# Self-attention in a decoder kernel: projections without padding, maxima in pairs of heads, reciprocals spread by DMA

### What does this kernel compute?

```python
for l in range(4):                                   # decoder, 16 heads of 16 features
    q, k, v = split(rmsnorm(x, n1[l]) @ Wqkv[l].T + bqkv[l])
    q, k = apply_rope(heads(q), cos, sin), apply_rope(heads(k), cos, sin)
    x = x + merge(softmax(q @ k.T * 0.25 + causal) @ heads(v)) @ Wo[l].T + bo[l]
    x = x + cross_attention(x, memory)
    x = x + silu(h3 @ Wg[l].T) * (h3 @ Wu[l].T) @ Wd[l].T
...
q, k, v = heads(layernorm(x) @ w_qkv + b_qkv)         # the later self-attention
x = x + merge(softmax(q @ k.T / 4) @ v) @ w_out + b_out
```

### What does the change do?

A new function, `wide_attention`, with its own plan, `wide_plan`, takes the place of `attention` for the two self-attentions; cross-attention and the mixture keep the old one. Features are ordered by dimension and then head, without padding, so that one projection of 128 columns serves eight heads (two groups). POOL does the rotation (with a copy of the rows swapped by DMA) and splits q and k in three bf16 parts; DMAs bring them into the slots of the first products ("hi") and the stacks ("stack"). The products for the maxima are issued two heads at a time; the causal mask of these is added by DVE within the reduction, while that of the transposed scores remains a product on PE. The maxima are split, transposed in one product and brought into the stack by DMA ("shift"). Denominators go out by DMA ("den"), are inverted on DVE, go to DRAM and come back spread over the partitions; POOL multiplies. The weights of the gate and up products are loaded during the third normalisation, not during self-attention.

In the diff, ("hi", g) and ("stack", g) are DMA jobs for group g, and `slots` are the places after each score unit of group g where other jobs are put. Its core is:

```diff
-                elif what in ("qf", "kf"):
-
-                    base = (what[0],) + job[1:]
-                    take(pe, job)
-                    consumed(pe, base)
-                    m = pe.matmul(bank(job)[:, :], K.fold, T.turned[:, turns[base] % 2, :], start=True, stop=True)
-                    give(m, job)
...
+def wide_plan(G, steps, diag):
+    n = len(steps)
+    lead = [("p", 0, x, h) for x in "kq" for h in range(NH)]
+    lead += [("swap", 0, x) for x in "kq"] + [("v", 0, i) for i in range(TB // 2)]
+    chain = lambda m: [("c", m, x, h, k) for ks in (range(4), range(4, 7)) for x in "kq" for h in range(NH) for k in ks]
+    lead += chain(0)[0:16] + [("hi", 0)] + chain(0)[16:] + [("stack", 0), ("hi", 1)]
+    lead += [("m", 0, x, a) for x in range(len(diag)) if diag[x][0] < 4 for a in range(2)] + [("split", 0, 0), ("t", 0, 0), ("shift", 0, 0)]
+    plan = list(lead)
+    late, waiting = [], []
+    for g in range(G):
+        m = g // 2
+        slots = [[] for _ in range(2 * n)]
+        def spread(jobs, first, room):
+            for k, job in enumerate(jobs):
+                slots[min(2 * n - 1, first + k * room // max(1, len(jobs)))].append(job)
+        if g == 0:
+            spread([("m", 0, x, a) for x in range(len(diag)) if diag[x][0] >= 4 for a in range(2)]
+                   + [("split", 0, 1), ("t", 0, 1), ("shift", 0, 1)], 0, 2 * sum(h == 0 for h, _, _ in steps))
+        if g + 1 < G:
+            slots[0 if g else 1].append(("stack", g + 1))
+        if g % 2 == 0 and m + 1 < G // 2:
+            spread([("p", m + 1, x, h) for x in "kq" for h in range(NH)] + [("swap", m + 1, x) for x in "kq"], 0, 6)
+            spread(chain(m + 1), 4, 2 * n - 4)
+        if g % 2 == 1 and g + 1 < G:
+            slots[0].append(("hi", g + 1))
+            slots[2].append(("hi", g + 2))
+        if g % 4 == 2 and g + 2 < G:
+            spread([("v", g // 4 + 1, i) for i in range(TB // 2)], 8, 8)
+        if g % 4 == 0 and g:
+            spread([("y", g // 4 - 1, i) for i in range(TB // 2)], 18, 6)
+        if g + 1 < G:
+            first = 0 if g else 2 * sum(h == 0 for h, _, _ in steps)
+            spread([("m", g + 1, x, a) for x in range(len(diag)) for a in range(2)], first, int(0.94 * (2 * n - first)))
+            slots[2 * n - 1] += [("split", g + 1, 0), ("t", g + 1, 0), ("shift", g + 1, 0)]
+        k = 0
+        for s, (h, i, _) in enumerate(steps):
+            for a in range(2):
+                plan.append(("S", g, s, a))
+                plan += slots[k]
+                k += 1
+                if waiting and waiting[0][0] <= 0:
+                    plan.append(waiting.pop(0)[1])
+                waiting = [(c - 1, job) for c, job in waiting]
+            plan += late
+            if late and late[-1][0] == "o":
+                _, gg, hh = late[-1]
+                plan.append(("den", gg, hh))
+                waiting += [(5, ("r", gg, hh)), (5, ("store", gg, hh)), (8, ("bcast", gg, hh)), (11, ("z", gg, hh))]
+            late = [("PV", g, s)]
+            if s == n - 1 or steps[s + 1][0] != h:
+                late.append(("o", g, h))
+    plan += late
+    plan += [job for _, job in waiting]
+    plan += [(x, G - 1, NH - 1) for x in ("den", "r", "store", "bcast", "z")]
+    plan += [("y", G // 4 - 1, i) for i in range(TB // 2)]
+    return plan
...
+def wide_attention(nc, tag, T, K, rope, tokens, w, causal, scale, out_rows, loads=()):
...
+                elif what == "m":
+                    i, p, cols, _ = pieces[job[2]]
+                    if job[2] == 0 and job[3] == 0:
+                        pe.wait_ge(hi_in[g % 2], 16 * 8 * (g // 2 + 1))
+                    for u in range(2):
+                        take(pe, job + (u,))
+                    for u in range(2):
+                        rows = slice(32 * (2 * job[3] + u), 32 * (2 * job[3] + u) + HD)
+                        ins = pe.matmul(bank(job + (u,))[:, 0:cols], T.hi[rows, g % 2, 0, i * P:(i + 1) * P],
+                                        T.hi[rows, g % 2, 1, p * HALF:p * HALF + cols], start=True, stop=True)
+                        give(ins, job + (u,))
+                elif what == "t":
+                    i0, i1 = span(*job[1:])
+                    take(pe, job)
+                    pe.wait_ge(s["shift_made"], splits[job[1:]])
+                    give(pe.matmul(bank(job)[0:12 * (i1 - i0), 0:P], T.shift12[:, 0:12 * (i1 - i0)], K.ident_bf,
+                                   start=True, stop=True), job)
+                elif what == "S":
+                    st, a = job[2:]
+                    h, i, c0 = steps[st]
+                    if st == 0 and a == 0:
+                        pe.wait_ge(stacked[g % 2], 16 * 12 * (g // 2 + 1))
+                        pe.wait_ge(s["cleared"], 3)
+                    if a == 0 and i == 0 and h < shift_parts(g):
+                        sem, count = shift_in(g, h)
+                        pe.wait_ge(sem, count)
+                    unit = 2 * (g * n_steps + st) + a
+                    if unit >= 2:
+                        pe.wait_ge(s["exp_done"], unit - 1)
+                    for u in range(2):
+                        j = 2 * a + u
+                        diag = causal and i * P >= h * HALF
+                        ins = pe.matmul(T.scores[:, unit % 2, u, c0:HALF], T.stack_k[0:ROWS, g % 2, j, i * P:(i + 1) * P],
+                                        T.stack_q[0:ROWS, g % 2, j, h * HALF + c0:(h + 1) * HALF], start=True, stop=not diag)
+                        if diag:
+                            ins = pe.matmul(T.scores[:, unit % 2, u, c0:c0 + P], K.ident_bf, K.mask_k, start=False, stop=True)
+                    ins.then_inc(s["scores_full"], 1)
...
+                        if diag:
+                            ins = dve.tensor_tensor_reduce(bank(job + (u,))[:, 0:cols], bank(job + (u,))[:, 0:cols],
+                                                           K.mask_wide[:, HALF - cols:HALF], -1.0, 3e38, ALU.add, ALU.min, to)
+                        else:
+                            ins = dve.tensor_reduce(to, bank(job + (u,))[:, 0:cols], AX.X, ALU.max, negate=True)
+                        release(ins, job + (u,))
...
+                    if two < i1:
+                        both = T.maxima_wide[:, 0, :, two:i1]
+                        t.add(dve.tensor_tensor(both, both, T.maxima_wide[:, 1, :, two:i1], ALU.min)); t.wait()
+                    t.add(dve.tensor_copy(at(0), rest)); t.wait()
+                    t.add(dve.tensor_tensor(rest, rest, at(0), ALU.subtract)); t.wait()
+                    t.add(dve.tensor_copy(at(1), rest)); t.wait()
+                    t.add(dve.tensor_tensor(rest, rest, at(1), ALU.subtract)); t.wait()
+                    dve.tensor_copy(at(2), rest).then_inc(s["shift_made"], 1)
+                elif what == "r":
+                    h = job[2]
+                    dve.wait_ge(den_in[h], 16 * (g + 1))
+                    if g:
+                        dve.wait_ge(stored[h], 16 * g)
+                    dve.reciprocal(T.inverse[:, h, :], T.den[:, h, :]).then_inc(s["inverse"], 1)
...
+                elif what == "hi":
+                    m, gp = g // 2, g % 2
+                    sync.wait_ge(s["chain"], max(links[("c", m, x, h, 3)] for x in "kq" for h in range(NH)) + 1)
+                    if g >= 2:
+                        sync.wait_ge(s["shift_made"], splits[(g - 2, shift_parts(g - 2) - 1)])
+                    for x in "qk":
+                        for j in range(4):
+                            sync.dma_start(T.hi[32 * j:32 * j + HD, gp, X[x], :],
+                                           T.parts[64 * gp + j:64 * (gp + 1):4, X[x], 0, :]).then_inc(hi_in[gp], 16)
+                elif what == "stack":
+                    m, gp = g // 2, g % 2
+                    sync.wait_ge(s["chain"], max(links[("c", m, x, h, 6)] for x in "kq" for h in range(NH)) + 1)
+                    if g >= 2:
+                        sync.wait_ge(s["scores_full"], (g - 1) * 2 * n_steps)
+                    for term, parts in enumerate(TERMS):
+                        for x, stack in (("q", T.stack_q), ("k", T.stack_k)):
+                            part = parts[0 if x == "q" else 1]
+                            sync.dma_start(stack[term * HD:(term + 1) * HD, gp, :, :],
+                                           T.parts[64 * gp:64 * (gp + 1), X[x], part, :]).then_inc(stacked[gp], 16)
+                elif what == "shift":
+                    part = job[2]
+                    i0, i1 = span(g, part)
+                    n = i1 - i0
+                    consumed(sync, ("t", g, part))
+                    if part:
+                        sync.wait_ge(*shift_in(0, 0))
+                    for k in range(3):
+                        for j in range(0, 4, 1 if g == 0 else 4):
+                            heads = 1 if g == 0 else 4
+                            sync.dma_start(T.stack_q[ROWS - 3 + k:ROWS - 2 + k, g % 2, j:j + heads, i0 * P:i1 * P],
```

(66 more changed lines are left out.)

460 lines of the change are left out of this document (327 added, 133 removed).

### What does the profiler show before the change?

How to read it: one execution, slowest core, us unless ns; L and a number is a source line. 1 busy time by engine, 2 the same in 40 slices (tenths; PEclk the granted TensorE clock), 3 DMA queues, 4 the chain that set the end, 5 groups by cost and what they waited for, 6 DMA issues and landing times. The chain is left out here.

```text
span 6172.5 us, 62250 instructions
## 1 busy us (share of the span) xinstructions
PE 5174.9 (84%) x22788; PEld 2617.3 (42%) x22790; DVE 2541.5 (41%) x5632; ACT 1788.1 (29%) x2773; POOL 434.9 (7%) x450
## 2 busy tenths in 40 slices
PE   1589989989988889998988998889488799978688
PEld 0334345543444553444554343455254323235344
DVE  1555522245542225553223554221446576622223
ACT  0133432124333212333311334321011154533110
POOL 0110000011100001010001100000000100000000
PEclk9689889989988898998988898889789799989656
DMA  1111100011100001110001111000100110000000
GB/s 35 66 23 29 24 7 1 18 39 25 24 19 7 18 1 49 25 24 16 1 18 32 26 27 22 7 1 18 43 0 0 28 29 22 22 15 1 34 0 14
DMA packets 79962, 125.07 MB, mean 20 GB/s; under 512 B 35701, under 2 KB 41605, under 8 KB 75237
## 3 DMA queue, kind: packets, MB, share of 16 engines
q1 hardware_dynamic: 75332, 113.31, 7.0%
q10 hardware_dynamic: 4322, 7.74, 0.4%
HBM read 50.73 MB, written 4.19 MB: 9 GB/s over the span
## 5 line engine op out<-in xcount | busy, mean ns | idle before, releaser
L464 ACT ACTIVATE dec_probs<-scores 128x1024 f32<-128x1024 f32 (+3 forms) x832 | 671.4, 825 | 1432.7 <-PE scores L354 594.7
L548 DVE TENSOR_REDUCE dec_maxima<-ring 128x1 f32<-128x512 f32 (+3 forms) x1536 | 787.0, 553 | 246.5 <-PE ring L312 151.9
L351 PE MATMUL scores<-dec_stack_q,dec_stack_k 99*128 99x512 bf16 (+3 forms) x1536 | 445.5, 360 | 61.1 <-DMA dec_stack_q<-dec_shift_rows 36.5
L309 PE MATMUL ring<-dec_parts 32*128 32x512 bf16 (+3 forms) x1536 | 473.9, 367 | 14.7 <-ACT dec_parts L426 10.2
L775 PE MATMUL scores<-normed_T,main_rows 128*128 128x512 f32 x1024 | 442.4, 592 | 5.8 <-PEq L81 5.8
L270 PE MATMUL ring<-normed_T,dec_w_slots 128*128 128x512 f32 x768 | 376.2, 622 | 9.6 <-PEq L81 6.1
L381 PE MATMUL heads_ps<-dec_probs,dec_values 128*17 128x512 f32 (+3 forms) x3072 | 378.2, 568 | 0.1
L548 DVE TENSOR_REDUCE s_maxima<-ring 128x1 f32<-128x512 f32 x512 | 319.6, 684 | 29.7 <-PE ring L309 28.9
L309 PEld LDWEIGHTS ring<-dec_parts 32*128 32x128 bf16 x1536 | 124.5, 92 | 433.8 <-issue 288.0
L464 ACT ACTIVATE s_probs<-scores 128x1024 f32<-128x1024 f32 x256 | 253.6, 1022 | 181.2 <-PE scores L351 178.5
L775 PEld LDWEIGHTS scores<-normed_T,main_rows 128*128 128x128 f32 x1024 | 194.2, 190 | 244.5 <-issue 243.9
(11 more groups left out here) (397 smaller groups left out, 7259.4 us busy)
## 6 DMA issues: line engine op xcount, KB each, us to landing
dec_stack_q<-dec_parts SPq DMA_DIRECT2D x768, 32.0 KB, 2.0
dec_stack_k<-dec_parts SPq DMA_DIRECT2D x768, 32.0 KB, 2.0
dec_w_slots<-in_w_slots SPq DMA_DIRECT2D x9, 1024.0 KB, 5.0
s_stack_q<-s_parts SPq DMA_DIRECT2D x192, 32.0 KB, 1.9
s_stack_k<-s_parts SPq DMA_DIRECT2D x192, 32.0 KB, 2.0
dec_w_outs<-in_w_outs SPq DMA_DIRECT2D x5, 1024.0 KB
main_rows<-in_w_gate SPq DMA_DIRECT2D x4, 1024.0 KB, 6.9
main_rows<-in_w_up SPq DMA_DIRECT2D x4, 1024.0 KB, 9.0
```

Of the source, the lines that this page charges most:

```text
L309: m = pe.matmul(bank(job)[:, 0:cols], narrow(g, "q")[rows, i * P:(i + 1) * P], narrow(g, "k")[rows, p * HALF:p * HALF + cols], start=True, ...
L351: m = pe.matmul(T.scores[:, unit % 2, b, c0:HALF], keys[:, i * P:(i + 1) * P], queries[:, h * HALF + c0:(h + 1) * HALF], start=True, stop= ...
L464: act.activation(T.probs[:, n % 2, a * banks:(a + 1) * banks, c0:HALF], T.scores[:, unit % 2, 0:banks, c0:HALF], ACT.Exp, scale=scale).the ...
L548: release(dve.tensor_reduce(T.maxima[:, p, i, job[2]:job[2] + 1], bank(job)[:, 0:cols], AX.X, ALU.max, negate=True), job)
```

### What were the times without the change?

| | before |
|---|---|
| median of 3 runs | 6167.17 us (6160.77 to 6174.42) |
| span of the profiled execution | 6172.5 us |
| PE busy | 5174.9 us (84%) |
| PE weight loads busy | 2617.3 us (42%) |
| DVE busy | 2541.5 us (41%) |
| ACT busy | 1788.1 us (29%) |
| POOL busy | 434.9 us (7%) |
| instructions | 62250 |

### What happened to the run time?

New time over old: 1.0313, so slower.

The changed kernel takes 6375.2 us (median of 4 runs, 6357.28 to 6383.56) where the kernel before takes 6170.8 us: a ratio of 1.0313, 95% interval 1.0285 to 1.0342. It is slower, by about 204 us, although PE has much less to do.

A forecast was written before the change was run, and what follows sets the result against it. PE was taken to bound the kernel, busy 74.89 of 80 us in mid self-attention. Gains of 780 us less 355 us of costs gave about 425 us, raised to 455 us for overlap with existing idle time: 5710 us, between 5530 and 5870 us.

The forecast's parts named there:

- "What leaves PE counts nearly in full": Decoder self-attention: projections, fold, mask products, transpositions leave PE, about 450 us; later self-attention and small products, another 130 us.
- The way to the other side: Self-attention groups: POOL and DMAs into "stack" lag, each group waits 20 us at its start, clock falls; 6250 us; slower 0.04.
- The lead-in, "about even": Ahead of the first score product: claimed to stay about even, with no microseconds put in the sum.
- The wait for "hi" behind the stack: Odd groups: first product for the maxima waits behind 20 issues of 0.59 us, about 11 us, 15 times: 165 us lost.
- The wait for the shift at each boundary: Between groups: split and transposition right ahead of the next scores cost 5 us, 7 boundaries in 5 attentions: 165 us lost.
- Pairs and waits around denominators: Self-attention: pairs of heads on different PE rows may run at once and waits around denominators go: 200 us gained.
- The tails: Ends of the self-attentions: three DMAs in a row cost some 25 us in all.
- "DVE and POOL stay below PE": Self-attention: DVE gets the mask within its reductions, POOL the rotation and split; both stay below PE.

### Why was the prediction wrong?

The prediction was 5710 us, faster by 455 us; the kernel takes 6375.2 us and is slower by 204 us.

Two steps of the prediction failed outright, and a third was mis-sized: it took all of PE's remaining work at the clock of the kernel before, it put the lead-in (the time ahead of the first score product) at about even, and it priced the wait for the operand "hi" too low. The main causes of the loss are longer lead-ins, a wait of 16 us in most odd groups, and PE's lower clock. The profiled runs show where the time went. The lead-in and the first group of the five self-attentions take 834.7 us together, against 634.1 us before: 201 us lost, about as much as the whole kernel lost. The other seven groups should have gained twice as much, but they take 2113.3 us, against 2130.0 us before. Two causes ate that gain, and both were isolated:

- In three of the four odd groups of each self-attention PE stands for about 16 us, because "hi" is issued behind the twelve DMAs of the stack. With these DMAs issued one group earlier, and nothing else changed, the kernel took 6124.6 us, 251 us less.
- PE's clock fell (a granted clock of 1 is 2.4 GHz, 0.5 is 1.2 GHz). With the products for the maxima over 32 partitions again, half of them zeros, and nothing else changed, the kernel took 6182.1 us, 193 us less, at a granted clock of 0.805 and not 0.774. The kernel before, with only these products cut to 16 partitions, went from 6188.0 to 6319.6 us and from 0.860 to 0.830.

Both repairs together gave 5936.9 us, 0.9604 of the time before: two details turn a gain of 4% into a loss of 3%. The other seven groups then take 1703.5 us, 426 us less than before, and the lead-ins and first groups still 826.0 us. That these lose 192 to 201 us is read from the traces; no run took it away.

Point by point:

- "What leaves PE counts nearly in full", 450 + 130 us: what was named did leave. Fold and mask products of the maxima are gone from the groups, projections fell from 376.2 to 277.1 us even at a lower clock, transpositions from 180.0 to 80.1 us. But this step failed, because the sum took all other PE work at the clock of the kernel before. The score products of the later self-attention, the same 512, went from 402 to 519 ns each and from 160.3 to 215.0 us; with the products with the values and their fellows in the decoder the four largest such groups grew by 89.5 + 50.5 + 54.7 + 51.1 = 246 us. The prediction had no term for the clock; it named it only in the way to the other side, and there as an effect of gaps. Gaps are one part of it: after a 15.8 us wait PE ran the next 13 us at 0.50. The other part needs no gap while it lasts: 58.45 of 60 us busy at 0.50.
- The lead-in, "about even": this step failed too, as a term put at nothing without a reason. The first score product of the first layer does start at 324.1 us, against 319.2 us, but two thirds of the products for the first group's own maxima had moved behind it (half in the later self-attention). In the third layer the lead-in takes 70.0 us, against 60.7, and the first group 94.1 us, against 62.5; PE idles 79 us of the two together, against 16. It waits 19.6 us for "hi", which comes after POOL's rotation, 15.9 and 7.9 us for the two parts of the shifts, and the rest mostly for DVE. In the later self-attention the two take 176.3 us, against 138.9.
- The wait for "hi" behind the stack, 11 us in 15 odd groups, 165 us: the place and the mechanism were right, the size was not. It is 15.8 us. The twenty issues alone take 12.75 us, not 11 (their count times 0.59 is 11.8), and "hi" lands 5.7 us after the last of them, behind 1.5 MB of the stack; the prediction had no term for the landing. Outside the lead-ins that makes about 240 us, and the clock after each wait comes on top: an odd group of the decoder took 66.6 us with the wait and 42.2 us without it.
- The wait for the shift at each boundary, 5 us, 165 us: at a boundary PE waited 1.8 us for the split and 3.2 us for the DMA, as predicted (7 boundaries in 5 attentions are 175 us, not 165). Moving it three units earlier won nothing (6138.7 us against 6124.6 us), because PE then waited for DVE: four waits of 425 us became 408 us.
- Pairs and waits around denominators, 200 us: the products for the maxima did get denser, 473.9 to 316.0 us in the decoder at a lower clock, and the waits around denominators are gone. But PE now waits for two banks, 159 us in the decoder and 52 us after it; not waiting for both at once took 57 us off.
- The tails, 25 us: they cost nothing. From the last score product to the end of the output projection the third layer takes 20.5 us, against 21.5.
- "DVE and POOL stay below PE": right, 2341.9 and 770.0 us of the span. But in the lead-in PE waits for POOL's chain all the same.
- The way to the other side, waits of 20 us in every group and a falling clock, 6250 us: nearer to what happened than the forecast, but not by its mechanism. No wait for the stack itself shows; the waits were 16 us for "hi" in three groups of eight, the clock fell without gaps too, and the lead-ins did the rest.

With both repairs the kernel gains about 250 us, not 455 us, although the 165 us that the prediction had set aside for "hi" are then saved as well. Of what is missing, 192 us lie in the lead-ins and first groups. The waits for the shifts (176.6 us in the decoder, those of the lead-ins and first groups among them), the split (80.7 us) and the banks (172.5 us) are still in that run, and its clock is 0.823 and not 0.860; how the rest divides among these was not tested.

### What carries over to other kernels?

A sum of removed PE time holds only at an unchanged clock: before adding up, look at the granted clock of the stretches, and ask what the work that remains looks like without the large products that go. On a queue that issues in order, put the transfer that the engine needs first ahead of the large one, and price the wait from the issue of the first of them to the landing of the last. When products that were not changed get longer in the profile after, read the clock before searching for contention. When work moves out of a lead-in, time the lead-in and the first group together: the start of the first score product hid 201 us here.

### What was unexpected?

- Reading 16 partitions instead of 32 in a product, with the same columns and the same result, made two kernels slower, by 193 us and by 132 us, through the clock of everything around it. In the later self-attention one group takes 82.0 us at 0.52 with 16 and 58.7 us at 0.91 with 32. The 16 partitions don't force the low level: the group before it, with 16 as well, took 77.0 us at 0.82, a wait of 16.4 us included. What in the chip does this was not tested; runs show the two levels and the one edit between them.
- PE can be busy 58.45 of 60 us and stay at 1.2 GHz (0.50) all the while. The Trainium skill, "TensorE: Matmul & The Clock Gate", section "HAM oscillation — how this bites in real kernels", tells of a kernel whose clock falls at each wait for a DMA. This case's trace agrees for the wait: 0.53 during it, 0.50 in the 13 us after it. But here the low clock also lasts without such a wait, as in the group of 82.0 us.
- Two products for the maxima on different rows of PE take hardly more than one: two of 512 columns of 16 partitions span 0.61 us at the lower clock, where the mean of one is 602 ns (the line below). The Trainium skill, "TensorEngine Tiling (Array Packing)", section "Key Properties", says that tiles operate independently; the trace agrees.

```profile
5445.35 0.61 PE L693 MATMUL ring<-s_hi 16*128 16x512 bf16 x2 [16.43 <-DMA s_hi<-s_parts]
```
